# Tokens and first queries of a relative-position attention layer in halves of 256 tokens, with the second queries issued later

## The edit

The four transpositions go as two halves of two tiles into a bank each (`ps_turn[:, 0]`, `ps_turn[:, 1]`), with the weights of quad 0 issued between the halves and those of quad 1 behind the second; `xfT` is written in two instructions. The first queries are two products of 256 columns into a bank each (`query_halves`), copied by ScalarE and by VectorE in halves. Query 1 on TensorE goes from ahead of head 0's turn to behind it. The load of `front` is two transfers, the first queries' weights first, with a semaphore of their own; one semaphore is merged with another.

```diff
-    "front": [("wk", P), ("wq_first", 2 * P)],
+    "front": [("wq_first", 2 * P), ("wk", P)],
...
+        query_halves = (ps_guard[:, 0, 0:2 * P], ps_score[:, 0, 0:2 * P])
...
         # SyncE
-            for name, src in (("first", first_in), ("front", front_in), ("back", back_in)):
-                eng.dma_start(packs[name], src).then_inc(s[f"{name}_in"], 16)
+            eng.dma_start(packs["first"], first_in).then_inc(s["first_in"], 16)
+            eng.dma_start(packs["front"][:, 0:P], front_in[:, 0:P]).then_inc(s["query_in"], 16)
+            eng.dma_start(packs["front"][:, P:3 * P], front_in[:, P:3 * P]).then_inc(s["front_in"], 16)
+            eng.dma_start(packs["back"], back_in).then_inc(s["back_in"], 16)
...
         # TensorE
+            def quad_weights(q):
+                o, at = (acc, ps_score[:, 0, :])[q // 2], q % 2 * 2 * P
+                if q == 2:
+                    wait("back_in", 16)
+                    wait("turn_q_done", 1)
+                mm(o[:, at:at + 2 * P], wp4[q], span2, start=q % 2 == 0, stop=False,
+                   skip_group_check=True)
+                i = mm(o[:, at + RF:at + D], ident, own, start=False, stop=q % 2 == 1, skip_group_check=True)
+                if q % 2:
+                    i.then_inc(s["w_ps"], 1)
+
             def turn_weights(n):
                 for q in range(2 * n, 2 * n + 2):
+                    quad_weights(q)
...
-            for t in range(T):
-                wait("zn_ready", t + 1)
-                i = tr(ps_turn[:, 0, t * P:(t + 1) * P], zn[:, t, :], ident)
-            i.then_inc(s["zT_ps"], 1)
-            wait("turn_in", 16)
-            turn_weights(0)
+            for half in range(2):
+                for t in range(2):
+                    wait("zn_ready", 2 * half + t + 1)
+                    i = tr(ps_turn[:, half, t * P:(t + 1) * P], zn[:, 2 * half + t, :], ident)
+                i.then_inc(s["zT_ps"], 1)
+                if half == 0:
+                    wait("turn_in", 16)
+                quad_weights(half)
+            wait("query_in", 16)
+            for half in range(2):
+                wait("xfT_ready", half + 1)
+                mm(query_halves[half], wq4[0], xfT[:, 2 * half * P:(2 * half + 2) * P], start=True, stop=True)\
+                    .then_inc(s["q_ps"], 1)
             wait("front_in", 16)
-            wait("xfT_ready", 1)
-            query(0)
             mm(ps_score[:, 1, :], wk, xfT[:, :], start=True, stop=True).then_inc(s["k_ps"], 1)
-            query(1)
...
             for n in front_steps:
                 ready(n - LEAD)
+                if n == -FIRST:
+                    query(1)
                 maxima_row(n - LEAD)
...
         # VectorE
             turn_weights(0)
-            turn_queries(0)
+            for half, tokens in enumerate((late_tokens, early_tokens)):
+                wait("q_signed_done", half + 1)
+                i = eng.scalar_tensor_tensor(turn_q[:, 0, tokens], query_halves[half], q_low, q_signed[:, 0, tokens].bitcast(F32),
+                                             ALU.mult, ALU.subtract)
+            i.then_inc(s["turn_q_done"], 1)
...
         # ScalarE
-            wait("zT_ps", 1)
-            eng.activation(xfT[:, :], ps_turn[:, 0, :], ACT.Identity, bias=norms[:, 1:2], scale=norms[:, 0:1])\
-                .then_inc(s["xfT_ready"], 1)
+            for half, tokens in enumerate((late_tokens, early_tokens)):
+                wait("zT_ps", half + 1)
+                eng.activation(xfT[:, tokens], ps_turn[:, half, 0:2 * P], ACT.Identity, bias=norms[:, 1:2], scale=norms[:, 0:1])\
+                    .then_inc(s["xfT_ready"], 1)
             turn_weights(0)
-            query(0)
+            for half, tokens in enumerate((late_tokens, early_tokens)):
+                wait("q_ps", half + 1)
+                eng.activation(q_signed[:, 0, tokens], query_halves[half], ACT.Copy, scale=q_sign)\
+                    .then_inc(s["q_signed_done"], 1)
```

More of the change, by code:

```diff
@@ L264, in build @@
                  "score_ps exp_done pv_done oT_done oTT_ps rhead_done attn_done "
-                 "chunk_hi chunk_lo chunk_hi_v chunk_lo_v pick_done xn_rstd bias_done main_hi_done main_lo_done mg_ps "
+                 "chunk_hi chunk_lo chunk_hi_v chunk_lo_v pick_done bias_done main_hi_done main_lo_done mg_ps "
                  "mmax_done mrow_done mmaxT_ps mmaxT_done mainrow_in mscore_ps "
@@ L268, in build @@
                  "attnT_ps attnT_ready wo_ps src2_done bvar brstd z2_ready z2T_ps x2T_ready x2_hi_done "
-                 "x2_lo_done logit_ps esel_done dve_chain gate_ready gateT_ps first_sent gateT_done hid_ps "
+                 "x2_lo_done logit_ps esel_done dve_chain gate_ready gateT_ps first_sent query_in gateT_done hid_ps "
                  "relu_done gsel_ps stored_gated fused_gated hid_hi_done hid_lo_done held_hi_done held_lo_done "
@@ L622, in _ @@
             mm, tr, wait = eng.matmul, eng.transpose, lambda name, n: eng.wait_ge(s[name], n)
+            def quad_weights(q):
[8 more added lines that the diff above has]
+                    i.then_inc(s["w_ps"], 1)
             def turn_weights(n):
-                o = (acc, ps_score[:, 0, :])[n]
-                if n == 1:
-                    wait("back_in", 16)
                 for q in range(2 * n, 2 * n + 2):
[L630 to L634, removed]
+                    quad_weights(q)
             def query(q):
@@ L1079, in turn_queries @@
             def turn_queries(q):
-                wait("q_signed_done", q + 1)
+                wait("q_signed_done", q + 2)
                 eng.scalar_tensor_tensor(turn_q[:, q, :], query_bank[q], q_low, q_signed[:, q, :].bitcast(F32),
@@ L1326, in query @@
             def query(q):
-                wait("q_ps", q + 1)
+                wait("q_ps", q + 2)
                 eng.activation(q_signed[:, q, :], query_bank[q], ACT.Copy, scale=q_sign).then_inc(s["q_signed_done"], 1)
             wait("first_in", 16)
-            wait("zT_ps", 1)
-            eng.activation(xfT[:, :], ps_turn[:, 0, :], ACT.Identity, bias=norms[:, 1:2], scale=norms[:, 0:1])\
-                .then_inc(s["xfT_ready"], 1)
+            for half, tokens in enumerate((late_tokens, early_tokens)):
+                wait("zT_ps", half + 1)
+                eng.activation(xfT[:, tokens], ps_turn[:, half, 0:2 * P], ACT.Identity, bias=norms[:, 1:2], scale=norms[:, 0:1])\
+                    .then_inc(s["xfT_ready"], 1)
             turn_weights(0)
-            query(0)
+            for half, tokens in enumerate((late_tokens, early_tokens)):
+                wait("q_ps", half + 1)
+                eng.activation(q_signed[:, 0, tokens], query_halves[half], ACT.Copy, scale=q_sign)\
+                    .then_inc(s["q_signed_done"], 1)
             wait("k_ps", 1)
@@ L1518, in _ @@
             wait("var_ready", 2)
-            eng.tensor_tensor(rstd[:, 0, :], var[:, 0, :], minus_half[:, 0, :], ALU.pow).then_inc(s["xn_rstd"], 1)
+            eng.tensor_tensor(rstd[:, 0, :], var[:, 0, :], minus_half[:, 0, :], ALU.pow).then_inc(s["rstd_ready"], 1)
             def add(h):
@@ L1554, in ready @@
                         low(QH * r + h)
-            wait("xn_rstd", 1)
+            wait("rstd_ready", 2)
             for t in range(T):
```

## The computation

```python
xn = _layernorm(x)                             # x: (8, 512, 128)
s  = attention(xn, Wq, bq, Wk, bk, Wv, bv, Wo, bo)      # one wide head

# the layer with 16 heads of 8 values, on xn again:
z  = _layernorm(xn) * ln1_g + ln1_b
q  = (z @ wq).reshape(Bs, Ss, 16, 8)
k  = (z @ wk).reshape(Bs, Ss, 16, 8)
v  = (z @ wv).reshape(Bs, Ss, 16, 8)
p  = (pe @ wp).reshape(2 * Ss - 1, 16, 8)      # pe: sines and cosines of the lag
ac = einsum('bihd,bjhd->bhij', q, k)
bd = einsum('bihd,phd->bhip', q, p)[:, :, i, i - j + Ss - 1]
att = softmax((ac + bd) * scale)
src = xn + (att @ v) @ wo
f  = src + mixture_of_32_experts(_layernorm(src) * ln2_g + ln2_b)

out = x + s * silu(f)
```

## Baseline

| what | before |
|---|---|
| time, median of 3 runs (lowest to highest) | 164.17 us (164.05 to 164.21) |
| the profiled execution's own time | 164.58 us |
| its span, slowest core (all cores) | 162.8 us (161.8 to 162.8 us) |
| busy share of the span: TensorE, VectorE, ScalarE, GpSimd | 95%, 73%, 63%, 62% |
| busy in 5 to 10 us: TensorE, VectorE, ScalarE, GpSimd | 5.00, 2.28, 0.78, 3.65 us |
| busy in 10 to 15 us | 5.00, 3.29, 3.81, 3.63 us |
| busy in 15 to 20 us | 5.00, 5.00, 4.17, 3.67 us |
| busy in 20 to 25 us | 5.00, 5.00, 4.36, 3.61 us |
| granted TensorE clock, mean of the slowest core | 0.995 of full speed |

### Profiler output for the unedited kernel

How to read it: one execution, slowest core, us unless ns; L and a number is a source line. 1 busy time by engine, 2 the same in 40 slices (tenths; PEclk the granted TensorE clock), 3 DMA queues, 4 the chain that set the end, 5 groups by cost and what they waited for, 6 DMA issues and landing times.

```text
span 162.8 us, 2449 instructions; the slowest of 8 cores (161.8 to 162.8 us)
## 1 busy us (share of the span) xinstructions
PE 155.4 (95%) x773; PEld 107.0 (66%) x773; DVE 119.2 (73%) x239; ACT 102.7 (63%) x197; POOL 101.1 (62%) x90
## 2 busy tenths in 40 slices
PE   5899999999999999999999999999999999999980
PEld 2266775766474756567464735888777888888970
DVE  3538999999596987969682884548679955699154
ACT  3067897998468795778584963636866661486021
POOL 5495778499778675699940330061069999997021
PEclk9999999999999999999999999999999999999998
DMA  5892530354230300303230244000069999400001
GB/s 95 220 322 93 179 114 20 92 150 125 65 108 14 117 0 3 117 25 97 65 93 3 64 133 131 0 0 0 18 116 317 268 312 248 161 4 0 0 0 66
DMA packets 8053, 16.10 MB, mean 99 GB/s; under 512 B 1188, under 2 KB 2664, under 8 KB 8040
## 3 DMA queue, kind: packets, MB, share of 16 engines
q1 hardware_dynamic: 7464, 15.03, 31.6%
q10 hardware_dynamic: 576, 0.92, 2.5%
HBM read 13.58 MB, written 0.85 MB: 89 GB/s over the span
## 4 chain that ended last, share of the span: by engine, by line
PE 75%; issue 8%; DVE 7%; POOL 4%; DMA 2%; ACT 1%; POOLq 0%; DVEq 0%
PE ps_score L757 8%; PE ps_acc L771 7%; PE ps_score L758 7%; PE ps_guard L713 5%; PE ps_turn L713 4%; PE ps_acc L975 3%; PE ps_acc L978 3%; PE ps_acc L976 3%; DVE rowmax L1098 3%; DMA xin<-x 2%; PE ps_score L952 2%; PE ps_score L958 2%; PE ps_turn L952 2%; PE ps_turn L953 2%; PE ps_turn L958 2%
## 5 line engine op out<-in xcount | busy, mean ns | idle before, releaser
L1098 DVE TENSOR_REDUCE rowmax<-ps_guard 128x1 f32<-128x512 f32 x34 | 22.7, 682 | 8.1 <-PE ps_guard L713 8.0
L1537 POOL TENSOR_TENSOR u_b<-rot_a,u_a 78x512 fp32r<-78x512 f32 x16 | 20.9, 1305 | 10.7 <-ACT u_a L1350 10.5
L1525 POOL TENSOR_TENSOR rot_a<-rot_a,rot_b 128x512 f32<-128x512 f32 x16 | 20.5, 1281 | 4.7 <-DVE rot_b L1094 4.5
L757 PE MATMUL ps_score<-u_a,k_a 128*128 128x512 f32 x56 | 23.0, 411 | 0.1
L758 PE MATMUL ps_score<-u_b,k_b 107*128 107x512 f32 x56 | 22.1, 396 | 0.0
L1591 POOL TENSOR_TENSOR u_b<-prob,u_a 128x512 fp32r<-128x512 f32 x12 | 15.2, 1324 | 9.1 <-ACT u_a L1476 9.1
L1098 DVE TENSOR_REDUCE rowmax<-ps_turn 128x1 f32<-128x512 f32 x30 | 19.9, 683 | 0.1
L1421 ACT ACTIVATE prob<-ps_score 128x512 f32<-128x512 f32 x28 | 16.5, 598 | 4.6 <-PE ps_score L758 4.0
L1421 ACT ACTIVATE over_vals<-ps_score 128x512 f32<-128x512 f32 x24 | 14.1, 595 | 7.3 <-PE ps_score L758 7.3
L771 PE MATMUL ps_acc<-prob,vhead 128*32 128x512 f32 x64 | 16.5, 604 | 0.0
L757 PEld LDWEIGHTS ps_score<-u_a,k_a 128*128 128x128 f32 x56 | 10.5, 188 | 6.5 <-issue 2.3
(11 more groups left out here) (270 smaller groups left out, 401.6 us busy)
## 6 DMA issues: line engine op xcount, KB each, us to landing
k_b<-spill_gate SPq DMA_DIRECT2D x5, 512.0 KB, 9.5
k_a<-spill_gate SPq DMA_DIRECT2D x5, 512.0 KB, 10.2
stage<-in_keys SPq DMA_DIRECT2D x8, 256.0 KB, 3.0
stage<-in_values SPq DMA_DIRECT2D x8, 256.0 KB, 2.9
u_b<-u_a SPq DMA_DIRECT2D x8, 112.0 KB
prob<-in_main SPq DMA_DIRECT2D x1, 643.0 KB, 9.9
spill_k<-u_b SPq DMA_DIRECT2D x2, 256.0 KB, 2.2
vals_hi<-turn_w SPq DMA_DIRECT2D x8, 64.0 KB, 2.0
```

Of the source, the lines that this page charges most:

```text
L757: mm(o, k_a[:, slot(h), keys_at], u_a[:, slot(h), :], start=True, stop=False)
L1098: eng.tensor_reduce(rowmax[:, n // TICKS, n % TICKS:n % TICKS + 1], work["guard", n][0], X, ALU.max)\
L1525: eng.tensor_tensor(rot_a[:, h % 2, :], rot_a[:, h % 2, :], rot_b[:, h % 2, :], ALU.add)\
L1537: eng.tensor_tensor(u_b[0:D, slot(h), :], rot_a[0:D, h % 2, :], u_a[0:D, slot(h), :].bitcast(F32), ALU.subtract).then_inc(s["u_lo_done"], 1)
```

## Forecast, written ahead of the run

VectorE (15 to 25 us) and TensorE (transpositions to scores) were taken as full, so delays reach the end and gains must pass both. Both ending 0.1 us late gave 164.17 + 0.1 = 164.27; predicted 164.25 us, 163.75 to 164.75.

## Measured

New time over old: 1.0137, so slower.

The change made the kernel slower: 166.61 us, the median of four runs, against 164.19 us for the kernel before in the same rounds. The ratio is 1.0137 (95% interval 1.0115 to 1.016), which is 1.0137 x 164.19 - 164.19 = 2.25 us. One of the four runs, at 170.49 us, was in a slow state and is left out of the ratio.

The account below looks back on a forecast made before the run.

Parts of the forecast that it names:

- The halves save 0.35 us ahead of the first queries: Transpositions on TensorE: with the first weight product between the halves, an estimated 0.35 us saved of their 1.01 us.
- Head 0's turn starts 0.57 us earlier: Rotation of head 0 on TensorE, behind the second queries before: claimed to start near 12.05 us instead of 12.62.
- TensorE then stands idle about 0.45 us, and the second weight product is 0.29 us later: TensorE around head 0's rotation: idle 0.45 us ahead, then 0.86 us of second queries; second weight product at 13.55.
- VectorE's second query operation comes 0.1 us earlier: VectorE's second query operation, at 14.42 us before: claimed about 0.1 us earlier, which doesn't help.
- VectorE's second weights come 0.12 us later and the first guard 0.1 later: VectorE's weights at 15.79 us instead of 15.67; at the first guard TensorE, 0.29 later, gives back its 0.2 gap.
- Both engines thus end about 0.1 us late: End of VectorE and TensorE: both about 0.1 us late, so 164.17 + 0.1 = 164.27 us, no measurable change.
- The strongest way to a clear loss: Copies on ScalarE not sooner, early 0.35 us gain fails: head 0 at 12.4, everything behind 0.45 late, 164.6 us.

## Afterwards

### Why the prediction was wrong

The kernel became 1.4% slower (2.25 us), where no measurable change was forecast, 164.25 us in a range of 163.75 to 164.75.

**Main cause.** VectorE's copy of the key tables (128x1024) had to let GpSimd's subtraction of head 0 finish first. In the kernel before, the copy began 0.27 us ahead of the subtraction; the change made the copy 0.19 us later and the subtraction 0.24 us earlier, so the subtraction came first by 0.16 us. The copy then took 1.68 us in place of 0.68, and VectorE, which is full from there on, handed the 1.0 us on: the six cores of the profile that kept their clock have spans about 1 us longer than before. With one wait added, which kept the subtraction behind the copy and left all of the change in place, the ratio fell from 1.0137 to 1.0015 (0.9992 to 1.0039). With one wait added to the kernel before, which held the copy back until the subtraction was done, the ratio rose to 1.0207.

The Trainium skill, in "SBUF — State Buffer", "Who interferes with whom", says that VectorE and GpSimd share one pair of ports, that a VectorE copy in a two-port mode and a GpSimd operation exclude each other on it, and that whichever starts first holds it for the whole instruction. By that rule the loser waits for the whole rest of the winner, and both traces agree within 0.15 us. After the change the copy had 1.13 us of the subtraction ahead of it and ended 0.55 us behind it, where it takes 0.68 alone; before, the subtraction had 0.41 us of the copy ahead of it and ended 1.15 us behind it, where the next one took 1.30. That the copy runs in such a mode isn't shown directly, but it moves 1024 elements per partition in the 0.68 us in which VectorE's products move 512.

**The sequel.** The late copy delayed VectorE's next product, which frees the bank of the third guard, and TensorE waited 0.64 us for it. Behind that wait the granted clock fell to 0.50 on two of the eight cores of the profile; these have spans of 164.7 and 164.5 us, the other six 162.9 to 163.7. In each of the three executions behind the ratio, two or four cores have a mean clock under 0.99, and the slowest core is one of them. With three products that nobody reads put into that wait, and the collision left as it was, no core's mean clock was under 0.99 in four executions, and the ratio was 1.0082. The difference of 0.55%, about 0.9 us, is what the clock cost. The Trainium skill, in "TensorE: Matmul & The Clock Gate", Part 1, says that the array runs at either 1.2 or 2.4 GHz and that activity is what holds the higher one; the rows agree in so far as filling the wait was enough to keep 1.00.

**The sum.** By the ratios, the halves with their banks and the split load, and the second queries left in their old place, give 0.36 us (0.9978); the later second queries take about 0.6 (to 1.0015), the collision about 1.1 (to 1.0082) and the clock about 0.9 (to 1.0137). The intervals of the ratios reach 0.14% to 0.24% to either side, so the parts are estimates.

**Step by step.**

- *The halves save 0.35 us ahead of the first queries.* Right: on core 0 they started at 8.55 us in place of 8.90.
- *Head 0's turn starts 0.57 us earlier.* Nearly: 11.13 in place of 11.66, 0.53 earlier.
- *TensorE then stands idle about 0.45 us, and the second weight product is 0.29 us later.* The wait was 0.62 us and the product 0.41 us later (12.31 to 12.72): mis-sized. By the prediction's own numbers TensorE is free at 11.82 - 0.35 = 11.47 and waits until 12.05, which is 0.58. The later second queries cost about 0.6 us, which the halves' 0.36 partly pays: the kernel that kept this wait but had the subtraction behind the copy was as fast as before within its interval.
- *VectorE's second query operation comes 0.1 us earlier.* Wrong in sign: it came 0.19 later (13.46 to 13.65), as it waited 0.65 us for the queries, which now leave TensorE behind head 0's turn and have still to pass through ScalarE.
- *VectorE's second weights come 0.12 us later and the first guard 0.1 later.* Close: 0.19 (14.72 to 14.91) and 0.06 (15.62 to 15.68). The first is close by luck: the weights were late because VectorE handed on the 0.19 of its second query operation, without idle time between, and not because of the weights' sign copy.
- *Both engines thus end about 0.1 us late.* This step failed. It carried a delay of 0.1 us along VectorE as if the instructions behind it kept their lengths. The very next one was the copy of the key tables, within 0.3 us of GpSimd's subtraction, which the traces show it can't overlap, and a shift of 0.43 us between the two cost 1.0 us on VectorE and, through the clock, 0.9 more. Without the collision the step would have been nearly right: the kernel with the subtraction held behind the copy lost 0.25 us, within its interval of nothing.
- *The strongest way to a clear loss.* The prediction named the early gain as what might fail, with 164.6 us. That gain came; the loss had another source.

The warning was in the trace of the kernel before, in a row that the prediction didn't look at: GpSimd's subtraction of head 0 took 1.56 us where the next, of the same shape, took 1.30. It was already waiting on the copy, but on an engine with room: starting it 0.75 us later still, in the kernel with the added wait, cost nothing that the times show.

### What to carry to other kernels

When a change shifts two engines against each other by a few tenths of a microsecond, look for instructions there that take longer than their equals in the same trace: they can mark a pair that can't overlap, and the price depends on which comes first. If the order matters, hold it with a wait (here the ratio went from 1.0137 to 1.0015) and don't leave it to chance. Count a wait on TensorE twice, once for its length and once for the clock that may fall behind it.

### What the runs showed of the hardware

- A blocked instruction doesn't show as idle time: the copy is recorded as a longer instruction (1.68 us), and VectorE as busy all along. The view of waits doesn't name the cause; the lengths do.
- With a wait of 0.64 us on TensorE ahead of the third guard, and one of 0.62 us some 6 us earlier, ahead of head 0's turn, the clock fell on two of eight cores of the profile. With the earlier wait alone (0.61 us), or with the later one filled, it fell on none. In the kernel before with the copy held back, a wait of 1.16 us ahead of the third guard let it fall on six of eight, for between 3 and 7 us. Cores with the same waits differed.
